# A graph layer's row fetches: two chunks a stride instead of one, each into its own fixed place

**Profiler page.** How to read it: one execution, slowest core, us unless ns; L and a number is a source line. 1 busy time by engine, 2 the same in 40 slices (tenths; PEclk the granted TensorE clock), 3 DMA queues, 4 the chain that set the end, 5 groups by cost and what they waited for, 6 DMA issues and landing times.

```text
span 5309.6 us, 75503 instructions
## 1 busy us (share of the span) xinstructions
PE 3420.5 (64%) x14177; PEld 2564.0 (48%) x14178; DVE 1649.9 (31%) x3729; ACT 942.1 (18%) x2020; POOL 3323.2 (63%) x3569
## 2 busy tenths in 40 slices
PE   5565666666565655555656566566666666789998
PEld 4444444444443433434444444444444444578887
DVE  8411111111121211241121111112111127867777
ACT  6200000000000000040000000000000006645556
POOL 0277777777777777737777777777777773511111
PEclk5677788787887777788788877888787887889999
DMA  4634443443443443363344443444344333421111
GB/s 118 211 108 111 110 110 109 111 111 109 110 113 109 111 109 108 104 196 108 110 110 109 110 110 108 110 110 112 109 110 110 108 109 100 149 78 50 52 49 40
DMA packets 446007, 574.56 MB, mean 108 GB/s; under 512 B 249387, under 2 KB 324814, under 8 KB 445518
## 3 DMA queue, kind: packets, MB, share of 16 engines
q0 software_dynamic: 167808, 457.22, 29.4%
q1 hardware_dynamic: 228014, 99.66, 7.6%
q10 hardware_dynamic: 49952, 15.39, 1.3%
HBM read 513.40 MB, written 58.26 MB: 108 GB/s over the span
## 4 chain that ended last, share of the span: by engine, by line
SPq 31%; POOL 27%; issue 18%; PE 16%; DVE 4%; DMA 3%; ACT 1%; ACTq 0%; POOLq 0%; DVEq 0%
SPq L236 27%; POOL spare L748 27%; PE ps L2133 7%; PE ps L2148 4%; SPq L232 3%; PE ps L1918 2%; DMA spare<-messages,idx_stage 1%; PE ps L1831 1%; PE ps L1803 1%; DMA rows_mem<-in_x_dram 1%; ACT acc L966 1%; DVE spare L1512 0%; DVE spare L1503 0%; PE ps L2051 0%; PE ps L1940 0%
## 5 line engine op out<-in xcount | busy, mean ns | idle before, releaser
L748 POOL DMA_INDIRECT spare<-messages,idx_stage x3272 | 3093.5, 945 | 1169.3 <-issue 1136.4
L1918 PE MATMUL ps<-spare 128*128 128x256 f32 x6544 | 2169.4, 491 | 1484.6 <-DMA spare<-messages,idx_stage 1396.0
L1918 PEld LDWEIGHTS ps<-spare 128*128 128x128 f32 x6544 | 1518.6, 243 | 2091.4 <-DMA spare<-messages,idx_stage 1063.0
L1306 DVE TENSOR_TENSOR spare<-ps,tables 128x1024 f32<-128x1024 f32 x420 | 511.3, 1219 | 1398.8 <-PE ps L1918 1376.8
L1323 DVE TENSOR_TENSOR acc<-acc,ps 128x256 f32 x416 | 175.5, 422 | 1949.9 <-PE ps L1803 1638.1
L883 ACT ACTIVATE win_rows<-ps 128x512 f32<-128x512 f32 x208 | 124.2, 597 | 3266.1 <-PE ps L1918 3217.1
L809 POOL DMA_INDIRECT out_dram<-acc x112 | 112.4, 1003 | 525.9 <-DVE acc L1753 392.9
L2133 PE MATMUL ps<-acc 128*128 128x256 f32 (+1 forms) x2048 | 416.6, 356 | 4.6 <-issue 3.4
L2133 PEld LDWEIGHTS ps<-acc 128*128 128x128 f32 x2048 | 351.7, 191 | 47.4 <-issue 6.3
L2148 PE MATMUL ps<-acc 128*128 128x256 f32 x896 | 205.2, 380 | 0.8
L1940 PE MATMUL ps<-acc,wconv 128*128 (+1 forms) x448 | 197.3, 587 | 3.1 <-DVE spare L1306 2.8
(11 more groups left out here) (290 smaller groups left out, 2149.0 us busy)
## 6 DMA issues: line engine op xcount, KB each, us to landing
rows_mem<-messages SPq DMA_DIRECT2D x4800, 1.0 KB
spare<-messages,idx_stage POOLq DMA_INDIRECT x3272
rows_mem<-messages ACTq DMA_DIRECT2D x1600, 1.0 KB
rows_mem<-in_x_dram SPq DMA_DIRECT2D x54, 448.0 KB, 4.0
acc<-routed_rows SPq DMA_DIRECT2D x48, 268.0 KB, 3.0
spare<-dinv_row ACTq DMA_DIRECT2D x50, 224.0 KB
messages<-spare SPq DMA_DIRECT2D x23, 448.0 KB, 6.2
spare<-in_x_dram SPq DMA_DIRECT2D x22, 448.0 KB, 4.6
```

Source lines behind the costliest of these rows:

```text
L748: pool.indirect_dma_start(out=slots[:, c % SLOTS, :], out_offset=None, in_=t_dram[layer], in_offset=bass.IndirectOffsetOnAxis(ap=idx_stage ...
L1306: dve.tensor_tensor(onehot[:, u, :, :], iota_ps.unsqueeze(1).to_broadcast(shape), relT[:, bass.ds(g * CPG, CPG)].unsqueeze(2).to_broadcast ...
L1918: last = pe.matmul(ps[0:WIN, q // 2, u * D:(u + 1) * D], onehot[:, u, j, 0:WIN], rows, start=j == 0, stop=j == chunks - 1)
```

**Starting point.**

| what | before |
|---|---|
| time, median of 3 runs | 5317.56 us (5317.03 to 5319.23) |
| profiled execution, its time and its span | 5311.3 us, 5309.6 us |
| GpSimd busy | 3323.2 us (63%) |
| TensorE busy | 3420.5 us (64%) |
| ScalarE busy | 942.1 us (18%) |
| gathers of GpSimd | 3272, 946 ns each |
| rows fetched by SyncE's queue, by ScalarE's | 4800, 1600 |
| chain that ended last, largest shares | SyncE's queue 31%, GpSimd 27%, issue 18%, TensorE 16% |

**Task.**

```python
def gcn_conv(x, W, b, src, dst, n_nodes):
    ...
    norm = dinv[s] * dinv[d]
    xw = x @ W
    msg = xw[s] * norm[:, None]
    out = jax.ops.segment_sum(msg, d, num_segments=n_nodes)
    return out + b
...
out = gcn_conv(x, W1, b1, src, dst, N_NODES)
out = jax.nn.relu(batch_norm(out, gamma1, beta1))
out = gcn_conv(out, W2, b2, src, dst, N_NODES)
```

**Patch.** Of every 64 chunks two are fetched row by row, the 32nd and the 64th; the last half stride of a layer has none, which makes 51 a layer. Buffer 0 always takes the first of the two and buffer 1 the second, so that the place of each row is a constant in the program. SyncE's queue fetches 68 rows of each chunk and ScalarE's 60, in four batches each. The semaphores and the counts that TensorE waits for follow. The table of node numbers is laid out by parity, and some semaphores of the setup are merged.

```diff
-SP_ROWS, ACT_ROWS = 96, 32
+SP_PARTS, ACT_PARTS = (16, 16, 16, 20), (16, 16, 16, 12)
+SP_ROWS = sum(SP_PARTS)
...
-            for n, node in enumerate(found):
-                eng.dma_start(far[row + n:row + n + 1, bass.ds(k % 2 * D, D)],
-                              t_dram[layer][bass.ds(node, 1), :]).then_inc(far_in[FAR_SEM[row + n]], 16)
+            for n, node in enumerate(found):
+                eng.dma_start(far[row + n:row + n + 1, par * D:(par + 1) * D],
+                              t_dram[layer][bass.ds(node, 1), :]).then_inc(far_in[par][2 * act + (row + n) % 2], 16)
+
+        def far_begin(eng, layer, g, par, own):
+
+            if not isinstance(g, int) or g >= 1:
+                eng.wait_ge(groups_used, (2 * g + par - 1) * RING + layer * NG)
+                hold(eng)
+            far_landed(eng, layer, g, par, own)
+            hold(eng)
...
-                chunk(0)
-                chunk(1)
-                with sp.Fori(2, FARS) as k:
-                    chunk(k)
+                for par in range(2):
+                    chunk(0, par)
+                with sp.Fori(1, STRIDES - 1) as g:
+                    for par in range(2):
+                        chunk(g, par)
+                chunk(STRIDES - 1, 0)
...
-                        if c == PER_STRIDE - 1:
-                            break
+                        if c % SLOTS == SLOTS - 1:
+                            continue
...
-                        if not isinstance(g, int) or g + 1 < FARS:
-                            far_part(g + 1, par * RING + q)
+                        if par == 1 and (not isinstance(g, int) or g + 1 < STRIDES):
+                            far_part(g + 1, 0, q)
+                        if par == 0 and (not isinstance(g, int) or g < STRIDES - 1):
+                            far_part(g, 1, q)
...
-                    if j == CPG - 1 and q == RING - 1 and par == 1:
-                        far_landed(pe, run, g + 1, range(5))
-                        return far[:, bass.ds(g % 2 * D, D)] if odd is None else far[:, odd * D:(odd + 1) * D]
+                    if j == CPG - 1 and q == RING - 1:
+                        far_landed(pe, run, g + 1, par, range(4))
+                        return far[:, par * D:(par + 1) * D]
```

More of the change, by code:

```diff
@@ L123, in gnn_moe @@
     TILES = FULLS + UNITS - TB * FULLS
[L124 to L127, removed]
+    FARS = (STRIDES, STRIDES - 1)
+    LAST_QUAD = (QUAD - 1) * (NG // RING) - (DEAD - 1)
+    assert 0 < DEAD < QUAD and STRIDE == 2 * RING and SP_ROWS + sum(ACT_PARTS) == EC and len(ACT_PARTS) == RING
     assert 3 < CATCH < STRIDES - 1 and NCH == STRIDES + 2 and NEAR_END <= NG - LEAD
@@ L225, in gnn_moe, with far_rows @@
         far = rows_mem[:, 0:2 * D]
[L226 to L231, removed]
+        far_ids = [[ring[P - 4 + 2 * par + act:P - 3 + 2 * par + act, 0:STRIDES * n].bitcast(I32).rearrange("p (s e) -> p s e", s=STRIDES)
+                    for act, n in enumerate((SP_ROWS, EC - SP_ROWS))] for par in range(2)]
+        def far_rows(eng, layer, g, par, row, upto):
+            act = row >= SP_ROWS
+            at = row - SP_ROWS * act
             _, found = nc.values_load_multi_w_load_instructions(
-                ids[:, bass.ds(k, 1), at:at + upto - row].rearrange("p s e -> p (s e)"), engines=[eng.engine], min_val=0, max_val=NPAD - 1,
+                far_ids[par][act][:, bass.ds(g, 1), at:at + upto - row].rearrange("p s e -> p (s e)"), engines=[eng.engine], min_val=0, max_val=NPAD - 1,
                 skip_runtime_bounds_check_because="src holds node numbers and the DMA checks its own address")
             for n, node in enumerate(found):
-                eng.dma_start(far[row + n:row + n + 1, bass.ds(k % 2 * D, D)],
-                              t_dram[layer][bass.ds(node, 1), :]).then_inc(far_in[FAR_SEM[row + n]], 16)
+                eng.dma_start(far[row + n:row + n + 1, par * D:(par + 1) * D],
[6 more added lines that the diff above has]
+            hold(eng)
         lin_tmps = [rbuf[:, u, :, :].rearrange("p b f -> p (b f)")[:, 0:KH * CH].rearrange("p (k n) -> p k n", k=KH) for u in range(2)]
@@ L351, in gnn_moe, with far_landed @@
         experts_in = sem("experts_in")
[L352 to L356, removed]
+        far_in = [sems(f"far_in{par}", 4) for par in range(2)]
+        FAR_ROWS = [SP_ROWS // 2, SP_ROWS // 2, (EC - SP_ROWS) // 2, (EC - SP_ROWS) // 2]
+        def far_landed(eng, layer, g, par, which):
             for n in which:
-                wait(eng, far_in[n], 16 * FAR_ROWS[n] * (k + layer * FARS))
+                wait(eng, far_in[par][n], 16 * FAR_ROWS[n] * (g + layer * FARS[par]))
                 hold(eng)
         edges_in, consts_in, w_row, dn_in, router_in = sem("edges_in"), sem("consts_in"), sem("w_row"), sem("dn_in"), sem("router_in")
-        group_ready = sem("group_ready")
         ident_ready, iota_ready, iota_bf_ready = sem("ident_ready"), sem("iota_ready"), sem("iota_bf_ready")
-        span_ready, span_all, flag_ready, w_ready = sem("span_ready"), sem("span_all"), sem("flag_ready"), sem("w_ready")
+        to_reduce, reduced, flag_ready, w_ready = sem("to_reduce"), sem("reduced"), sem("flag_ready"), sem("w_ready")
         edges_ready, dst_kept = sem("edges_ready"), sem("dst_kept")
@@ L369, in gnn_moe @@
         deg_onehot, deg_summed, dinv_ready = sem("deg_onehot"), sem("deg_summed"), sem("dinv_ready")
-        base_ready, deg_total, deg_checked, deg_flag, deg_kept = [
-            sem(n) for n in ("base_ready", "deg_total", "deg_checked", "deg_flag", "deg_kept")]
+        base_ready, deg_flag, deg_kept = [sem(n) for n in ("base_ready", "deg_flag", "deg_kept")]
         high_ready = sem("high_ready")
@@ L407, in gnn_moe @@
         y_biased, y_weighted, ids_ready, added = sem("y_biased"), sem("y_weighted"), sem("ids_ready"), sems("added", 2)
-        NCONST = 2 + 6 + 2
+        NCONST = 2 + 6 + 4
         NROUTER, NEXPERT = 4, 4 * NX + 2 * KH
@@ L483, in strides @@
             both(CATCH, CATCH)
-            with eng.Fori(CATCH + 1, STRIDES - 2) as g:
+            with eng.Fori(CATCH + 1, STRIDES - 1) as g:
                 stride(g, g)
-            stride(STRIDES - 2, STRIDES - 2)
             groups(STRIDES - 1, 0, per // 2, STRIDES - 1)
@@ L549, in _ @@
             sp.dma_start(src_i, src.rearrange("(t q e) -> q t e", q=P, e=GE)).then_inc(edges_in, 16)
-            far_src = src.rearrange("(s c e) -> s c e", c=PER_STRIDE, e=EC)[0:FARS, PER_STRIDE - 1, :]
-            for n, (a, b) in enumerate(((0, SP_ROWS), (SP_ROWS, EC))):
-                sp.dma_start(far_ids[n], far_src[:, a:b].unsqueeze(0)).then_inc(consts_in, 16)
+            far_src = src.rearrange("(s c e) -> s c e", c=SLOTS, e=EC)[:, SLOTS - 1, :].rearrange("(s h) e -> h s e", h=2)
+            for par in range(2):
+                for act, (a, b) in enumerate(((0, SP_ROWS), (SP_ROWS, EC))):
+                    sp.dma_start(far_ids[par][act], far_src[par:par + 1, 0:STRIDES, a:b]).then_inc(consts_in, 16)
             for n, w in enumerate((W1, W2)):
@@ L627, in far_chunks, with chunk @@
             def far_chunks(layer):
[L629 to L636, removed]
-                chunk(0)
-                chunk(1)
-                with sp.Fori(2, FARS) as k:
-                    chunk(k)
+                def chunk(g, par):
+                    far_begin(sp, layer, g, par, (0, 1))
+                    for n in range(len(SP_PARTS)):
+                        far_rows(sp, layer, g, par, sum(SP_PARTS[:n]), sum(SP_PARTS[:n + 1]))
+                for par in range(2):
+                    chunk(0, par)
+                with sp.Fori(1, STRIDES - 1) as g:
+                    for par in range(2):
+                        chunk(g, par)
+                chunk(STRIDES - 1, 0)
             sp.wait_ge(v_turned, NCH)
@@ L718, in _ @@
             pool.iota(iota_i, pattern=[[1, GWIN]], base=0, channel_multiplier=0).then_inc(iota_ready, 1)
-            pool.iota(group_i, pattern=[[P, NT]], base=0, channel_multiplier=1).then_inc(group_ready, 1)
+            pool.iota(group_i, pattern=[[P, NT]], base=0, channel_multiplier=1).then_inc(iota_ready, 1)
             pool.wait_ge(ident_ready, 1)
@@ L723, in _ @@
             pool.memset(zeros_bf, 0.0).then_inc(ident_ready, 1)
[L724 to L727, removed]
+            pool.wait_ge(to_reduce, 1)
+            pool.partition_all_reduce(flags[:, 1:2], flags[:, 0:1], P, RMAX).then_inc(reduced, 1)
+            pool.wait_ge(to_reduce, 2)
+            pool.partition_all_reduce(deg_check[0:LOW, 1:2], deg_check[0:LOW, 0:1], LOW, RADD).then_inc(reduced, 1)
             def gathers(layer):
@@ L887, in load_root, with far_part @@
                     act.dma_start(dinv_now, dinv_dram.rearrange("(o n) -> o n", o=1)[:, bass.ds(t * CH, CH)].to_broadcast([P, CH])).then_inc(dinv_in, 16)
-                def far_part(k, n):
+                def far_part(g, par, n):
                     if n == 0:
[L892 to L897, removed]
```

(45 more changed lines are left out.)

**Predicted.** The prediction took GpSimd's gathers, 1.25 us each, to bound the kernel, with both row queues fitting beside them. 52 fewer gathers save 65 us: 5317.6 − 65 = 5252 us, within 5238 to 5285 us.

**Outcome.** New time over old: 0.9864, so faster.

| what | before | after |
|---|---|---|
| time, median of 3 runs | 5317.56 us (5317.03 to 5319.23) | 5244.99 us (5242.99 to 5246.60) |
| ratio of the times, 95% interval | | 0.9864 (0.985 to 0.9878) |
| profiled span | 5309.6 us | 5241.3 us |
| gathers of GpSimd | 3272 | 3220 |
| rows by SyncE's queue, by ScalarE's | 4800, 1600 | 6936, 6120 |

The account below looks back on a forecast made before the run.

Parts of the forecast that it names:

- GpSimd sets the pace, and 52 gathers at 1.25 us are 65 us: Both layers: GpSimd issues a gather every 1.25 us; 26 fewer a layer, 52 in all, take off 65 us.
- GpSimd doesn't wait for either queue: Gathers in both layers: GpSimd's pace should stay, since it waits for neither SyncE's nor ScalarE's queue.
- A row at a constant place costs about half: Row issue: 237 ns at a constant place against 529 in the loop; with loads, 0.52 us against 0.86.
- 117 us a stride: SyncE's queue, twice 68 rows at the old price of 0.86 us a row: 117 us a stride.
- Both queues fit into a half stride: Per half stride: SyncE needs 35 us and ScalarE some 34 plus waits, against GpSimd's 38.75.
- the smaller margin: ScalarE, per half stride: 31 us for 60 rows and about 3 us of own work, plus waits.
- The rival: ScalarE's queue: 0.60 us a row plus 6 us, 42 us a half stride, ending near 5580 us; slower: 0.07.
- as much as GpSimd's stride: SyncE's queue before the change: 0.86 us a row, 83 us for 96 rows, set level with GpSimd's stride.

**Why the prediction was right, and where a term was missing.**

The prediction was 5252 us, between 5238 and 5285; the kernel took 5244.99.

- **GpSimd sets the pace, and 52 gathers at 1.25 us are 65 us.** Shown. This is the main cause: with one chunk a stride but the cheap row issue, 3272 gathers took 5305.96 us, 0.9987 of the kernel before; with two chunks and 3220 gathers the ratio is 0.9864. The difference is 65 us. With no row fetches and 3322 gathers the ratio is 1.0101. The pace is 1439 to 1441 gathers in 1800 us in all three. What followed the last gather took 917.5 us before and 917.2 after, so nothing was gained there.
- **GpSimd doesn't wait for either queue.** As a reason this was too strong. GpSimd waits for slots that TensorE frees, and TensorE waits for the rows: with the places computed again GpSimd stood still for 1787.8 us. The pace stayed after the change because the queues kept up.
- **A row at a constant place costs about half.** It was read from the first two chunks of the kernel before, 237 ns in place of 529. After the change the median row took 225 ns on SyncE's queue and 235 on ScalarE's, inside the loops too. With the loads of the numbers, 96 rows with constant places took SyncE's queue from 1011.8 to 1057.7 us in the kernel with one chunk a stride, 0.48 us a row where the prediction had 0.52. Put back to a computed place, with two chunks, the median row took 529 and 552 ns, and the kernel 6999 us. For that case the prediction had 117 us a stride against GpSimd's 77.5; 115.4 us were measured, so it had the right cause and size.
- **Both queues fit into a half stride.** They did: SyncE's queue waited 124.6 us for buffers in the first layer, 2.4 us for each of its 51 chunks. The prediction gave ScalarE the smaller margin, and the trace doesn't bear that out: in the two half strides from 1601 to 1678 us ScalarE, its rows issued, stood 11.4 us until TensorE was ready for its window copies, 5.7 us each. The rival was that ScalarE would pay 0.60 us a row and set the pace; in batches of 16 it paid some 0.47 us with the loads.
- **Missing from the sum: about 7 us.** The prediction saw that 96 rows took 83 us before, "as much as GpSimd's stride", and gave the excess no price. But 83 against 78.8 us adds up over a layer: TensorE waited for rows nine times, 157.3 us, all in the first layer, and near its end GpSimd lost pace. That layer's gathers took 9.5 us longer than the second layer's before, 0.2 us after. Cheap rows alone, with the gathers left as they were, brought 7.1 us (1.6 to 12.2). 65 and 7 are 72 of the 72.6 us measured; that these 7 us are the first layer's excess is likely, but not shown stretch by stretch.

Not settled: why SyncE's queue needed about 0.87 us a row in the first layer of the kernel before (693 rows in 600 us) and 0.83 in the second (721 in 600 us), where TensorE then never waited for rows. Nor why the kernel with one chunk at a constant place took 2.5 us more than the kernel before in the second layer's gathers and 2.4 us more between the layers.

**What to carry to other kernels.**

When GpSimd's gathers set the pace, a chunk of rows moved to queues with time to spare is worth one gather, 1.25 us here, as long as the queues finish within the time of the gathers that remain; compare the two per half stride before choosing the split. Give each small DMA in a loop a constant place on the SBUF side, by unrolling over the buffers, and let only the address that must vary come from a register: the row's instruction went from 529 to 225 ns. A chain that shows two engines in turn, 31% and 27% here, may mean that they are nearly level: the kernel in which GpSimd took over the row queues' work took 1.0% longer, so take such a share as a question and not as an answer.

**What the runs showed of the hardware.**

A row whose place in SBUF is worked out from the loop's counter costs more than the arithmetic for it. The DMA instruction itself took 529 ns in place of 237, and the packets changed. Queues of the kernel before, 235 to 300 us, where 126 rows of SyncE's queue had constant places, and then 1000 to 1080 us, where 92 had computed ones (q1 is SyncE's queue; packets, MB, share of time):

```profile
q1 hardware_dynamic: 253, 0.13, 0.7%
```

```profile
q1 hardware_dynamic: 2974, 0.10, 2.1%
```

That is 253 / 126 = 2 packets for a row of 1 KB at a constant place, and 2974 / 92 = 32 at a computed one. Over the whole kernel the packets fell from 446007 to 286396, although the two queues fetched 6656 more rows. The sizes in the trace show what a computed place did: SyncE's queue of the kernel before has 70656 packets of 64 bytes, 16 for each of the 4416 rows that it fetched at computed places, so each row of 1 KB was cut in 16. After the change neither queue has a packet of 64 bytes.

The Trainium skill, in "DMA: Bandwidth & Descriptors", section "Why a DMA increments its semaphore by 16 and not by 1", says that a DMA from SyncE or ScalarE runs on up to 16 DMA engines, and that software can split one contiguous row so that it is spread over them. The trace agrees: 16 packets of 64 bytes for a row at a computed place, one of 1024 bytes for a row at a constant place. That this cut is what makes the instruction slow is an inference, and no run here took it apart from the computed address.
